# Expert blocks of tiles 0 to 2 run between the steps that project, normalise and route tile 3

## The chip, the cores and the metric

The kernel runs on one core of one Trainium2 chip. The metric is device time of one execution, in microseconds (us). Engines are named as in the profile: PE is TensorE (PEld its weight loads), DVE is VectorE, ACT is ScalarE, POOL is GpSimd, SP is SyncE, which here only issues DMAs.

## What is computed

Attention with rotary embedding and a causal mask over 2,048 tokens of 128 features (16 heads of 8), a residual and a layer norm; then a mixture of 8 experts, two per token, another residual and norm:

```python
x = _layernorm(x + attn(x))                       # x: [1, 2048, 128]
scores = softmax(xf @ gate_w.T)                   # 8 experts
_, sel = top_k(scores + expert_bias, 2)
order = argsort(sel_flat, stable=True)            # rows grouped by expert
routed = xf[order // 2] * top_scores[order][:, None]
h = silu(xe @ w1[e]) * (xe @ w3[e])               # hidden 352, per expert e
out = zeros_like(xf).at[order // 2].add(h @ w2[e])
x = _layernorm(x + out)
```

## The kernel before, in words

Queries are cut into four tiles of 512. The heads are taken in four groups, so attention has 16 steps (tile, group), and a step takes one **quad** per key block of 128: tile 3 has 4 steps of 16 quads, 160 quads in all (`QUADS`), numbered t. In a quad PE makes the scores of four heads (L1222, masked by L1227), ACT exponentiates them (L750) and PE weighs the values into the bank `acc` (L1246); ahead of it PE computes scores once more in another orientation (L1152) so that DVE can take their maxima (L903), which the softmax of later steps needs. ACT copies a finished step's sums to `osb` (L757).

Every engine runs its own instruction list in order, and semaphores join them. A table, `side_jobs()`, puts the small jobs of a finished tile at fixed quads of the following tile's attention: `heads` (transpose, divide), `attnT`, `proj` (output projection, residual), `stats`, `norm`, `normT`, `gate` (gate logits), `score`, `pick0`, `pick1` (top two), `rank` (PE counts rows per expert), `place0`, `place1` (destination row and weight), `scale` (weigh the rows by their score and scatter them to DRAM). PE's jobs share the bank `side` in the order of `JOB_NO`. For tile 3 no attention is left, and its jobs stand one after the other behind the last quad (`TAIL` more positions without a quad).

Then the experts. Rows lie in DRAM in one region per expert, in `xs_dram`. When all four tiles are routed, SP writes a block of zero rows at each expert's end (L498, 8 DMAs), DVE works out a table `blk_tab` of 39 blocks (`NBLK`) of 128 rows: each block's expert and first row (L1029 to L1051). The loop over blocks, by engine, for block j:

- SP loads the block's rows to one of four places (`PLACES`, L511), for j of 4 or more once rows j-4 are transposed (`f_xT_ready`) and their destinations kept.
- DVE copies the expert's `w1`, `w3` for block j+1 (`copy_weights`, L1059, 2 copies), then multiplies the two halves of block j (L1071).
- PE: `hidden_T(j, 0)` (up), `rows_T(j+1)` (L1300), `hidden_T(j, 1)` (gate, L1305), `down(j-1)` (L1315).
- ACT: silu of block j (L812), copy of the transposed rows j+1 (L799), copy out of j-1 (L805).
- POOL scatters the results of block j (L662) and keeps the destinations of block j+4 (L655).

At the end the expert rows are loaded back in token order, x1 is added and the second norm is done and stored.

## Time and profile before

| | us |
|---|---|
| median of 3 runs | 655.88 (653.36 to 659.4) |
| the profiled execution | 663.02 |
| its span (core's first to last instruction) | 661.2 |
| PE busy in the span | 560.6 (85%) |
| DVE busy | 479.5 (73%) |
| ACT busy | 377.4 (57%) |
| POOL busy | 163.8 (25%) |

The page's 40 slices are 16.5 us each. For PE and its clock (digits are tenths):

```profile
PE   5679889989889989999999998999999407999940
PEclk9969889999979999999999998999999756999975
```

PE is nearly full until the 31st slice, has a hole from the 32nd to the 34th (about 513 to 550 us) in which its clock is at half, and is full again until the 38th. The shares of the table are averages over stages with different limits.

### The profile page before, as it was taken

What the parts mean: (1) busy time and instruction counts of PE and PEld (TensorE: products, weight loads), DVE (VectorE), ACT (ScalarE), POOL (GpSimd) and SP (SyncE); (2) the same over time, 40 slices, a digit from 0 to 9 for tenths busy, and PEclk for the clock granted to TensorE, in tenths of its full rate; (3) what the DMA queues carried; (4) which work ended last, traced back from release to release, by engine and by line L of the source; (5) the groups of instructions that cost most, each with busy time, mean ns of one, the idle gap of its engine ahead of it and who ended that gap; (6) DMA issues with size and microseconds to landing.
All of it is one profiled execution on the core that took longest, in us unless ns stands there. A gap on an engine that the chain in (4) does not pass through costs nothing.

```text
span 661.2 us, 23059 instructions
## 1 busy us (share of the span) xinstructions
PE 560.6 (85%) x9534; PEld 339.2 (51%) x9534; DVE 479.5 (73%) x1094; ACT 377.4 (57%) x852; POOL 163.8 (25%) x250
## 2 busy tenths in 40 slices
PE   5679889989889989999999998999999407999940
PEld 2336345645446545455565463463433307999940
DVE  6968778889959899979989888889600352555525
ACT  2234337666547666667777675677899122444413
POOL 5725005010340010250000000610000042555645
PEclk9969889999979999999999998999999756999975
DMA  6533004010120101030101000000000021222233
GB/s 166 167 99 96 21 13 135 13 54 21 36 86 7 49 3 53 3 87 3 53 3 54 3 3 2 28 12 2 2 3 2 1 62 49 67 65 68 56 115 100
DMA packets 35252, 30.77 MB, mean 47 GB/s; under 512 B 4371, under 2 KB 32989, under 8 KB 35149
## 3 DMA queue, kind: packets, MB, share of 16 engines
q1 hardware_dynamic: 30336, 22.86, 12.1%
q0 software_dynamic: 2272, 4.72, 2.1%
q10 hardware_dynamic: 2540, 1.72, 0.9%
q8 instruction: 76, 1.25, 0.8%
q14 instruction: 28, 0.22, 0.1%
HBM read 12.80 MB, written 6.85 MB: 30 GB/s over the span
## 4 chain that ended last, share of the span: by engine, by line
PE 45%; DVE 19%; issue 16%; POOL 9%; SPq 3%; ACT 3%; DMA 3%; another core or an unknown queue 0%; POOLq 0%; ACTq 0%; DVEq 0%
PE bank L1246 13%; DVE mpart L903 12%; PE scoresT L1222 11%; PE bank L1152 9%; POOL expert_rows L662 6%; PE scoresT L1152 5%; ACT probs L750 1%; DMA xres<-in_L_attn_x 1%; POOL probs L655 1%; PE scoresT L1227 1%; PE bank L1187 1%; PE bank L1157 1%; POOL routed_rows L612 1%; DVE stats L917 1%; PE bank L1179 1%
## 5 line engine op out<-in xcount | busy, mean ns | idle before, releaser
L750 ACT ACTIVATE probs<-scoresT 128x512 f32<-128x512 f32 (+3 forms) x640 | 296.9, 550 | 125.8 <-PE scoresT L1222 63.7
L903 DVE TENSOR_REDUCE mpart<-bank 128x1 f32<-128x512 f32 (+3 forms) x432 | 247.8, 604 | 30.9 <-PE bank L1157 14.6
L1222 PE MATMUL scoresT<-QA,KA 110*32 110x512 bf16 (+3 forms) x2560 | 241.5, 352 | 5.4 <-ACT probs L750 3.6
L1152 PE MATMUL bank<-KA,QA 107*32 107x512 bf16 (+3 forms) x1728 | 174.2, 359 | 16.7 <-DVE mpart L903 11.8
L1246 PE MATMUL bank<-probs,vaug 128*9 128x512 f32 (+3 forms) x1280 | 153.0, 533 | 0.5 <-issue 0.3
L903 DVE TENSOR_REDUCE mpart<-scoresT 128x1 f32<-128x512 f32 (+1 forms) x208 | 125.8, 605 | 13.0 <-PE scoresT L1157 6.1
L1222 PEld LDWEIGHTS scoresT<-QA,KA 110*32 110x32 bf16 x2560 | 90.3, 96 | 72.8 <-ACT probs L750 36.0
L1152 PEld LDWEIGHTS bank<-KA,QA 107*32 107x32 bf16 x1728 | 60.1, 98 | 69.3 <-DVE mpart L903 44.4
L1152 PE MATMUL scoresT<-KA,QA 107*32 107x512 bf16 (+3 forms) x832 | 86.5, 357 | 7.9 <-DVE mpart L903 7.6
L1227 PE MATMUL scoresT<-mask_kq,identb 128*32 128x32 bf16 (+3 forms) x1024 | 69.4, 201 | 0.0
L590 POOL CAST msplit<-negm 128x16 bf16<-128x16 f32 x16 | 3.2, 198 | 266.4 <-DVE negm L910 266.4
L1305 PE MATMUL scoresT<-probs,late_use 128*128 128x128 f32 (+1 forms) x468 | 65.1, 282 | 0.4 <-ACT probs L799 0.4
L1305 PEld LDWEIGHTS scoresT<-probs,late_use 128*128 128x128 f32 (+1 forms) x468 | 58.4, 189 | 0.7 <-ACT probs L799 0.7
L1071 DVE TENSOR_TENSOR probs<-probs,scoresT 128x384 f32<-128x384 f32 x39 | 21.6, 554 | 40.8 <-ACT probs L812 25.5
L662 POOL DMA_INDIRECT expert_rows<-probs x39 | 40.5, 1039 | 37.2 <-ACT probs L805 36.9
L1227 PEld LDWEIGHTS scoresT<-mask_kq,identb 128*32 128x32 bf16 x1024 | 42.8, 97 | 10.8 <-issue 4.2
L1152 PEld LDWEIGHTS scoresT<-KA,QA 107*32 107x32 bf16 x832 | 29.1, 97 | 35.2 <-DVE mpart L903 25.3
L1157 PE MATMUL bank<-mask_qk,identb 128*32 128x32 bf16 (+3 forms) x692 | 46.8, 209 | 0.4 <-issue 0.3
L1246 PEld LDWEIGHTS bank<-probs,vaug 128*9 128x9 f32 x1280 | 35.3, 91 | 12.4 <-issue 0.6
L612 POOL DMA_INDIRECT routed_rows<-routed,r_slot x32 | 31.7, 991 | 21.7 <-ACT routed L789 12.9
L934 DVE RECIPROCAL recip<-bank 128x16 f32<-128x16 f32 x16 | 4.1, 254 | 41.8 <-PE bank L1187 41.5
L1315 PE MATMUL bank<-pro,probs 128*128 (+1 forms) x234 | 32.7, 275 | 0.1
(153 smaller groups left out, 503.3 us busy)
## 6 DMA issues: line engine op xcount, KB each, us to landing
KA<-late_use SPq DMA_DIRECT2D x27, 128.0 KB
QA<-pro SPq DMA_DIRECT2D x108, 32.0 KB
pro<-in_L_ffn_w SPq DMA_DIRECT2D x16, 176.0 KB, 2.4
probs<-routed_rows SPq DMA_DIRECT2D x39, 66.0 KB
pro<-const_cos_sin SPq DMA_DIRECT2D x8, 256.0 KB
pro<-expert_rows SPq DMA_DIRECT2D x4, 512.0 KB, 5.5
QA<-pro SPq DMA_DIRECT2D x18, 64.0 KB
xres<-in_L_attn_x SPq DMA_DIRECT2D x4, 256.0 KB, 7.8
```

The source lines that it names most:

```text
L612: pool.indirect_dma_start(xs_dram, bass.IndirectOffsetOnAxis(ap=r_slot[:, i % 2, b, k:k + 1], axis=0), routed[:, r, :], None).then_inc(sca ...
L662: pool.indirect_dma_start(yt_dram, bass.IndirectOffsetOnAxis(ap=f_dst[:, j % (2 * PLACES), 0:1].bitcast(I32), axis=0), f_out[:, j % PLACES ...
L750: nc.scalar.activation(probs[:, t % 2, hh, q0:QT], st[:, st_bank(m), q0:QT], ACT.Exp, scale=SCALE).then_inc(exp_done, 1)
L903: V.tensor_reduce(mpart[:, n % 4, c, bb * G + hh:bb * G + hh + 1], max_bank(k)[:, 0:w], X, ALU.max).then_inc(max_read, 1)
L1071: V.tensor_tensor(f_hT[:, j % 2].rearrange("p c q -> p (c q)"), f_silu[:, j % 2, :], f_gate[j % 2], ALU.mult).then_inc(f_h_done, 1)
L1152: last = M.matmul(dst[own, 0:w], QA[0:SPAN, h, bb * P + lane * STRIP:bb * P + (lane + 1) * STRIP], KA[0:SPAN, h, c * QT:c * QT + w], start ...
L1157: last = M.matmul(dst[own, w - P + lane * STRIP:w], identb[:, own], mask_qk[:, lane * STRIP:P], start=False, stop=True, skip_group_check=True)
L1222: last = M.matmul(dst[own, q0:QT], KA[0:ROWS, h, kb * P + lane * STRIP:kb * P + (lane + 1) * STRIP], QA[0:ROWS, h, q0:QT], start=True, sto ...
L1227: last = M.matmul(dst[own, q0:q0 + (lane + 1) * STRIP], identb[:, own], mask_kq[:, 0:(lane + 1) * STRIP], start=False, stop=True, skip_gro ...
L1246: last = M.matmul(acc[hh * 32:hh * 32 + C + 1, q0:QT], vaug[:, kb, hh * GROUPS + RESIDUES[g], :], probs[:, t % 2, hh, q0:QT], start=kb == ...
L1305: last = M.matmul(dst[0:n, c * P:(c + 1) * P], f_w[:, j % 2, k, c * P:c * P + n], f_xT[:, j % 2, :], start=True, stop=True)
L1315: last = M.matmul(f_out_bank[j % 2], f_hT[0:n, j % 2, c, :], w2[0:n, bass.ds(e, 1), c, :], start=c == 0, stop=c == FC - 1)
```

## The change

Blocks 0 to 15 (`FULL` = 16) take rows of tiles 0 to 2 alone. Each expert's region begins with the rows of tiles 0 to 2, and those of them that fill a block of 128 are final before tile 3 is routed; whatever the routing, at least 16 such blocks exist. A first table (`table`, pieces 0 to 3, at quads 116 to 119 of tile 3's attention) lists them; a second one (pieces 4 to 7) lists the other 23 blocks, which hold the rest. The jobs of tile 3 move to positions between the halves of the blocks: position 161 + 2j is in the middle of block j, 162 + 2j at its end. The buffers of the expert loop move to memory that is free by then, so that rows 0 to 3 are loaded during attention; `f_w` lies where the exponentials were and waits for the last quad. SP writes the zero rows behind the load of block 15, ahead of that of block 16.

```diff
+FULL = (TOPK * (T - QT) - E * (P - 1)) // P
-    for i in range(TILES):
+    for i in range(TILES - 1):
         t = FIRST_QUAD[GROUPS * (i + 1)]
+    for d, kind in enumerate(("attnT", "proj", "stats", "norm", "normT", "gate", "score", "pick0", "pick1", "rank", "place0", "place1")):
+        put(QUADS + 2 + d, kind, TILES - 1)
+    for r in range(BPT * TOPK):
+        put(QUADS + 14 + r, "send", r)
+    for d in range(TABLE_PIECES):
+        put(FIRST_QUAD[GROUPS * (TILES - 1)] + 20 + d, "table", d)
+        put(QUADS + 14 + d, "table", TABLE_PIECES + d)
...
             sp.wait_ge(tab_done, 1)
-            sp.wait_ge(spares_written, 16)
-            sp.wait_ge(pads_written, 16 * E)
-            sp.wait_ge(scattered, 16 * BLOCKS * TOPK)
+            sp.wait_ge(rounded, 4 * TILES)
+            sp.wait_ge(scattered, 16 * (BLOCKS - BPT) * TOPK)
             for j in range(NBLK):
+                if j == FULL:
+                    sp.wait_ge(pad_first_ready, 1)
+                    for e in range(E):
+                        row = sp.value_load(pad_first[0:1, e:e + 1], min_val=0, max_val=E * CAP - P)
+                        sp.dma_start(xs_dram[bass.ds(row, P), :], padrow[:, e, :]).then_inc(pads_written, 16)
+                    sp.wait_ge(tab_done, 2)
+                    sp.wait_ge(spares_written, 16)
+                    sp.wait_ge(pads_written, 16 * E)
+                    sp.wait_ge(scattered, 16 * BLOCKS * TOPK)
...
             for j in range(NBLK):
                 if j + 1 < NBLK:
                     copy_weights(j + 1)
+                for kind, n in JOBS.get(QUADS + 1 + HALVES * j, []):
+                    job(kind, n)
                 dve.wait_ge(f_silu_done, j + 1)
...
                 V.tensor_tensor(f_hT[:, j % 2]..., ALU.mult).then_inc(f_h_done, 1)
+                for kind, n in JOBS.get(QUADS + 2 + HALVES * j, []):
+                    job(kind, n)
```

PE, ACT and POOL have the same two calls in their loops. POOL's `norm` (the inverse square root) stands behind its scatter of block 0, and its eight sends stand two by two behind the scatters of blocks 5 to 8. ACT's eight copies of tile 3's weighed rows, one `scale` job before, are spread likewise.

PE's list behind the last weighing of values, before the change (L1187 to L1203 are heads, attnT, proj, normT, gate and rank of tile 3; L1300 is `rows_T`):

```order
L1246 MATMUL bank<-probs,vaug 9x128 x4
L1187 MATMUL bank<-ident,osb 128x128 x4
L1189 MATMUL bank<-ident,attn 128x128 x4
L1191 MATMUL bank<-w_o,attnT 128x128 x4
L1193 MATMUL bank<-ident,xres 128x128 x4
L1195 MATMUL bank<-gw,late_use 128x8 x4
L1198 MATMUL bank<-r_mask,tri 128x32
```

The same place after (L1369 is `rows_T`, L1374 `hidden_T`, L1256, L1258, L1260 are heads, attnT and proj):

```order
L1315 MATMUL bank<-probs,vaug 9x128 x4
L1369 MATMUL bank<-ident,pro 128x128
L1374 MATMUL scoresT<-pro,probs 128x128 x2
L1374 MATMUL scoresT<-pro,probs 96x128
L1369 MATMUL bank<-ident,pro 128x128
L1256 MATMUL bank<-ident,osb 128x128 x4
L1374 MATMUL scoresT<-pro,probs 128x128 x2
L1374 MATMUL scoresT<-pro,probs 96x128
L1258 MATMUL bank<-ident,attn 128x128 x4
L1374 MATMUL scoresT<-pro,probs 128x128 x2
L1374 MATMUL scoresT<-pro,probs 96x128
```

The first block's matmuls stand right behind attention, with heads between its halves and attnT behind it.

DVE around block 4, after the change (L1119 and L1123 are `copy_weights(5)`, L1014 to L1018 pick0, L1138 the product of block 4, the rest pick1):

```order
L1119 TENSOR_LOAD blk_tab
L1119 ISA x2
L1123 ISA
L1123 COPY probs<-pro 128x352
L1123 ISA
L1123 COPY probs<-pro 128x352
L1014 TENSOR_REDUCE r_one<-r_biased 128x4
L1015 TENSOR_TENSOR r_tmp<-r_biased,r_one 128x32
L1016 SCALAR_TENSOR_TENSOR r_tmp<-r_tmp,iota_e 128x32
L1017 TENSOR_REDUCE r_one<-r_tmp 128x4
L1018 TENSOR_TENSOR r_hot<-iota_e,r_one 128x32
L1138 TENSOR_TENSOR probs<-probs,scoresT 128x384
```

Before the change, DVE had pick0 and pick1 in one run, with no copy and no product between them.

SP where the load of block 15 ends and the zero rows begin, after the change (the second group of four rows repeats eight times, then comes the load of block 16):

```order
L521 TENSOR_LOAD blk_tab
L521 ISA x2
L526 ISA
L526 DMA pro<-routed_rows 128x132
L514 TENSOR_LOAD pad_first
L514 ISA x2
L515 ISA
L515 DMA routed_rows<-padrow 128x132
```

Before the change these eight stood ahead of all 39 loads, and they now stand between the sixteenth and the seventeenth.

ACT around blocks 3 and 4, after the change (L846 silu, L832 rows, L787 the exponential of the gate logits, L838 copy out):

```order
L846 ACTIVATE probs<-scoresT 128x384
L832 ACTIVATE pro<-bank 128x128
L787 ACT_TABLE_LOAD
L787 ACTIVATE r_exp<-r_shift 128x32
L838 ACTIVATE probs<-bank 128x128
L846 ACT_TABLE_LOAD
L846 ACTIVATE probs<-scoresT 128x384
```

Two loads of ACT's function table are new, one on each side of that exponential.

## Rows read from the trace of the kernel before

**Rows 1.** Windows: busy time by engine, number of instructions, clock granted, DMA.

```profile
520.00:530.00 10.00, 2.99 (x12) 2.49 (x12) 4.40 (x25) 0.83 (x2) 1.17 (x2) 0.58 0.00 1
540.00:560.00 20.00, 10.64 (x67) 10.38 (x68) 4.64 (x13) 3.47 (x11) 6.69 (x11) 0.61 0.22 61
560.00:580.00 20.00, 20.00 (x182) 20.00 (x182) 11.17 (x29) 8.71 (x28) 11.50 (x20) 1.00 0.25 69
```

**Rows 2.** Timeline (start, length in us) of tile 3's tail jobs.

```profile
514.10 0.60 ACT L757 ACTIVATE osb<-bank 128x512 f32<-128x512 f32 x1 [0.53 <-PE bank L1246]
...
519.41 0.88 DVE L917 BATCH_NORM_STATS2 stats<-late_use 128x6 f32<-128x128 f32 x4
...
520.98 1.04 POOL L581 TENSOR_TENSOR rstd<-var_eps,minus_half 128x4 f32<-128x4 f32 x1 [44.93 <-DVE var_eps L922]
...
522.06 1.12 DVE L954 TENSOR_SCALAR xres<-late_use,mv,rstd 128x128 f32<-128x128 f32 x4 [1.16 <-POOL rstd L581]
...
525.03 1.87 PE L1195 MATMUL bank<-gw,late_use 128*128 128x8 f32 x8 [0.69 <-ACT late_use L777]
...
535.99 1.28 ACT L792 ACT_TABLE_LOAD   x1
```

**Rows 3.** Timeline of DVE: first and last of score to pick1, and of the table.

```profile
527.65 0.19 DVE L968 TENSOR_REDUCE r_one<-r_exp 128x4 f32<-128x32 f32 x1 [0.17 <-ACT r_exp L780]
...
531.00 0.19 DVE L984 TENSOR_TENSOR r_mask<-r_hot 128x32 bf16<-128x32 f32 x1
...
533.60 0.16 DVE L1030 SCALAR_TENSOR_TENSOR n_f<-iota_e,r_base 128x8 f32<-128x8 f32 x1
...
539.08 0.18 DVE L1051 TENSOR_SCALAR blk_tab<-blk_f 128x39 int32<-128x39 f32 x1
```

**Rows 4.** Timeline of the expert loop: rows_T(3), and one block from 581.58.

```profile
556.94 0.27 PE L1300 MATMUL bank<-ident,probs 128*128 128x128 f32 x1
...
581.58 0.83 PE L1305 MATMUL scoresT<-probs,late_use 128*128 128x128 f32 x6
...
581.93 0.59 DVE L1059 COPY late_use<-pro 128x352 f32 x2 [0.21 <-issue]
...
582.34 1.05 POOL L662 DMA_INDIRECT expert_rows<-probs  x1 [0.86 <-ACT probs L805]
...
582.45 0.49 ACT L812 ACTIVATE probs<-scoresT 128x384 f32<-128x384 f32 x1 [0.39 <-issue]
...
583.28 0.56 DVE L1071 TENSOR_TENSOR probs<-probs,scoresT 128x384 f32<-128x384 f32 x1 [0.75 <-ACT probs L812]
...
583.69 0.83 PE L1305 MATMUL scoresT<-probs,late_use 128*128 128x128 f32 x6
```

**Rows 5.** Timeline of the zero rows, tile 3's last scatter and the first block's rows.

```profile
534.72 8.12 SPq L498 DMA_DIRECT2D routed_rows<-padrow  x8
...
542.74 0.96 POOL L612 DMA_INDIRECT routed_rows<-routed,r_slot  x1 [0.30 <-issue]
544.01 0.96 POOL L612 DMA_INDIRECT routed_rows<-routed,r_slot  x1 [0.30 <-issue]
...
548.91 0.19 POOL L655 COPY probs<-probs 128x1 int32<-128x1 int32 x1 [3.94 <-DMA probs<-routed_rows]
```

**Rows 6.** Chain of waits: SP reads the first block's row number.

```profile
546.36 0.27 SPq L506
```

**Rows 7.** Windows, as rows 1, where PE has short holes.

```profile
400.00:405.00 5.00, 3.57 (x44) 1.46 (x48) 4.47 (x12) 2.90 (x6) 0.00 (x0) 0.71 0.01 3
405.00:410.00 5.00, 4.23 (x64) 1.88 (x60) 3.42 (x10) 2.16 (x4) 0.00 (x0) 0.95 0.00 0
521.00:522.00 1.00, 0.00 (x0) 0.00 (x0) 0.00 (x0) 0.00 (x0) 1.00 (x1) 0.78 0.00 0
```

**Rows 8.** Line L757 (starts of the copy ending a step): steps 11, 12, 13.

```profile
L757 ACT ACTIVATE osb<-bank x1: 628/628/628, 353.4 to 353.4; 128x512 f32<-128x512 f32 x1
...
L757 ACT ACTIVATE osb<-bank x1: 597/597/597, 403.1 to 403.1; 128x512 f32<-128x512 f32 x1
...
L757 ACT ACTIVATE osb<-bank x1: 628/628/628, 447.6 to 447.6; 128x512 f32<-128x512 f32 x1
```

More of the change, by code:

```diff
@@ L212, in side_jobs @@
         put(t, "product", j)
-    assert max(jobs) < QUADS + TAIL
+    assert max(jobs) <= QUADS + HALVES * FULL
     order = {"shift": 0, "heads": 1}
@@ L218 @@
 JOBS = side_jobs()
-BANKLESS = ("stats", "norm", "score", "pick0", "pick1", "place0", "place1", "scale")
+BANKLESS = ("stats", "norm", "score", "pick0", "pick1", "place0", "place1", "scale", "send", "table")
 JOB_NO = {j: c + AHEAD // (G * BPT) for c, j in enumerate(j for t in sorted(JOBS) for j in JOBS[t] if j[0] not in BANKLESS)}
@@ L624, in _ @@
             pool.wait_ge(xT_ready, TILES)
-            for t in range(QUADS + TAIL):
+            for t in range(QUADS + 1):
                 for n in range(STEPS):
@@ L655, in keep_destination, with tail_jobs @@
                 nc.gpsimd.tensor_copy(f_dst[:, j % (2 * PLACES), 0:1].bitcast(I32), f_in[:, j % PLACES, D:D + 1].bitcast(I32)).then_inc(f_dst_kept, 1)
+            def tail_jobs(t):
+                for kind, i in JOBS.get(t, []):
+                    if kind == "norm":
+                        inv_sqrt(i)
+                    if kind == "send":
+                        send(TILES - 1, i)
+            route(TILES - 1)
             for j in range(PLACES):
                 keep_destination(j)
+            tail_jobs(QUADS + 1)
+            tail_jobs(QUADS + 2)
             for j in range(NBLK):
+                tail_jobs(QUADS + 1 + HALVES * (j + 1))
                 pool.wait_ge(f_out_copied, j + 1)
@@ L741, in _, with jobs @@
             shift(0)
-            for t in range(QUADS + TAIL):
+            def jobs(t):
+                for kind, i in JOBS.get(t, []):
+                    if kind == "shift":
+                        shift(i)
+                    if kind == "attnT":
+                        act.wait_ge(side_ready, JOB_NO[kind, i] + 1)
+                        nc.scalar.activation(attnT[:], side[:].rearrange("p (b q) -> p b q", b=BPT), ACT.Copy).then_inc(side_read, 1)
+                    if kind == "normT":
+                        act.wait_ge(side_ready, JOB_NO[kind, i] + 1)
+                        if is_last(i):
+                            act.wait_ge(tab_done, 1)
+                        nc.scalar.activation(x1T, side[:].rearrange("p (b q) -> p b q", b=BPT), ACT.Copy).then_inc(side_read, 1)
+                    if kind == "gate":
+                        act.wait_ge(r_shifted, i + 1)
+                        nc.scalar.activation(r_exp[:], r_shift[:], ACT.Exp).then_inc(r_exped, 1)
+                    if kind == "send":
+                        b, k = i // TOPK, i % TOPK
+                        act.wait_ge(r_placed, TILES)
+                        act.wait_ge(pool_const, 2)
+                        act.wait_ge(scattered, 16 * BPT * TOPK * (TILES - 1))
+                        nc.scalar.activation(routed[:, i, 0:D], xres[:, (TILES - 1) * BPT + b, :], ACT.Identity,
+                                             scale=r_gate[:, b, k:k + 1]).then_inc(rows_scaled, 1)
+            for t in range(QUADS + 1):
                 if t < QUADS:
@@ L768, in _ @@
                     round_second(TILES - 1, 1)
-                for kind, i in JOBS.get(t, []):
-                    if kind == "shift":
-                        shift(i)
-                    if kind == "attnT":
-                        act.wait_ge(side_ready, JOB_NO[kind, i] + 1)
-                        nc.scalar.activation(attnT[:], side[:].rearrange("p (b q) -> p b q", b=BPT), ACT.Copy).then_inc(side_read, 1)
-                    if kind == "normT":
-                        act.wait_ge(side_ready, JOB_NO[kind, i] + 1)
-                        nc.scalar.activation(x1T, side[:].rearrange("p (b q) -> p b q", b=BPT), ACT.Copy).then_inc(side_read, 1)
-                    if kind == "gate":
-                        act.wait_ge(r_shifted, i + 1)
-                        nc.scalar.activation(r_exp[:], r_shift[:], ACT.Exp).then_inc(r_exped, 1)
-                    if kind == "scale" and is_last(i):
-                        act.wait_ge(r_placed, i + 1)
-                        act.wait_ge(pool_const, 2)
-                        if i:
-                            act.wait_ge(scattered, 16 * BPT * TOPK * i)
-                        for b in range(BPT):
-                            for k in range(TOPK):
-                                nc.scalar.activation(routed[:, b * TOPK + k, 0:D], xres[:, i * BPT + b, :], ACT.Identity,
-                                                     scale=r_gate[:, b, k:k + 1]).then_inc(rows_scaled, 1)
+                jobs(t)
             nc.scalar.activation(act_scratch[:], minus_half[:, 0:1], ACT.Silu)
@@ L807, in _ @@
             copy_rows_T(0)
+            act.wait_ge(pv_done, QUADS)
             for j in range(NBLK):
@@ L1326, in _ @@
                     rows_T(j + 1)
+                for kind, n in JOBS.get(QUADS + 1 + HALVES * j, []):
+                    job(kind, n)
                 pe.wait_ge(f_w_copied, 2 * j + 2)
@@ L1332, in _ @@
                     down(j - 1)
+                for kind, n in JOBS.get(QUADS + 2 + HALVES * j, []):
+                    job(kind, n)
             down(NBLK - 1)
```

124 lines of the change are left out of this document (78 added, 46 removed).

## Prediction

> **What bounds the kernel now.** I read the page's 40 slices first, then windows over the last 160 us, then the timeline of that part. Attention ends when ACT copies the last sums, at 514.1 [rows 2]. PE then has 3.0 us of work in 10 at a granted clock of 0.58, and in 540 to 560 a mean clock of 0.61; from 560 on it is busy without a gap at 1.00 [rows 1]. The hole is one serial chain over all engines: tile 3's jobs, DVE's single file of small linked operations (score to pick1 from 527.65 to 531.19, the table from 533.60 to 539.26 [rows 3]), eight scatters, the last at 544.01 and 1.27 apart [rows 5], SP's reading of a row number at 546.36 [rows 6], and rows on hand at 548.9 [rows 5]. Nothing else runs meanwhile, so this hole is time of the program.
>
> The expert loop that follows is bound by PE. Call S(j) the moment when PE begins the up half of block j. S runs at 2.11 a block (581.58 to 583.69 [rows 4]): 19 passes of 0.111, six for each of up, gate and down and one for the transpose. The transpose that starts at 556.94 stands 0.67 (six passes) behind S(2), so S(2) = 556.27. In such a block DVE spends 0.59 on weights, 0.56 on the product and 0.2 of "issue" [rows 4], thus 1.35 to 1.4 of 2.11, and has 0.7 left. The first two blocks ran at half clock.
>
> **What the change removes.** PE can start block 0 when attention ends. ACT still copies the sums (0.60), loads the silu table (1.28) [rows 2], runs its dummy and the copy of the rows (about 0.5 together, by the 0.49 of its largest block operation [rows 4]): S(0) = 514.1 + 2.5 = 516.6. At 2.11 a block S(2) would be 520.8, against 556.27: 35.4 gained, if nothing else cost anything.
>
> **What the jobs cost between the blocks.** On PE the jobs of tile 3 are short: heads and attnT about 0.5 each, proj 0.95, normT 0.5, gate 0.95 (its 1.87 was at half clock [rows 2]), rank 0.35: together 3.7. On DVE they are not: heads 0.6, proj 0.7, stats 1.57 (519.41 to 520.98), norm 1.12 [rows 2], gate 0.55, score and both picks 3.55, rank and places 1.85, and the second table about 5.0, a little under the 5.66 of the old one since it has 23 blocks and not 39 [rows 3]. That is 15 us in blocks 0 to 8, where DVE has 9 x 0.7 = 6.3 free. So DVE takes over as the bound of this stretch, and I followed both engines in their own order.
>
> *Blocks 0 to 2.* Up and gate of blocks 0 and 1 (4 x 0.67), two transposes, heads, attnT and proj put the end of gate(1) at 516.6 + 4.85 = 521.5. Behind it PE has down(0), up(2), a transpose, gate(2), down(1): 2.8, until 524.3. Then it must have x1 for normT. DVE has the product (0.56), stats (1.57); POOL takes up the inverse square root (1.04 [rows 2]) only behind its scatter of block 0, about 1.05, and a kept destination [rows 4, 5], at 524.1; DVE's norm (1.12) ends at 526.3. PE waits 2.0.
>
> *Blocks 3 to 5.* NormT, up(3), a transpose, the gate job and gate(3) follow, 2.9 in all, until 529.2 (ACT's copy of x1, 0.6, lies beside up(3)). From there DVE has product, score 0.9, weights 0.8, pick0 1.1, product, pick1 1.57: 5.8, until 535.0. PE has 3.55 of work until rank, which needs pick1: it waits 2.3. ACT's two new table loads (1.28 each) end before 531.6 and its silu before 532.1, while DVE reaches that product at 532.9: hidden here, by 0.8.
>
> *Blocks 5 to 9.* From 535.0 DVE has four times weights and product (1.35 to 1.4 each), rank, places and table: 12.4, until product(8) at 547.4; down(8) ends 0.67 later. PE's work in it is 9.4 or so, it waits 2.4 or so at weights and products. S(10) = 548.1, that is 31.5 after S(0), where 10 blocks alone take 21.1: 10.4 lost (3.7 PE's jobs, 6.7 waits). Before, S(10) was 556.27 + 8 x 2.11 = 573.15. Gain so far 25.05. Bounds for the loss: 3.7, if the waits vanish in the two-deep buffers, and 15, if each DVE operation stands alone on the path.
>
> **SP at block 16.** Rows 16 can be fetched only when eight zero rows are written, which SP begins behind the load of block 15, and that load waits for the transpose of rows 11, inside block 10, at 548.8. Then 0.4 until the load is out, 1.1 until the first zero row, 7.9 from the first to the last (8.12 for all eight [rows 5]), about 2.0 for landing (the load of a block's rows, of the same size, takes no less than the 2.55 next named, with its reading), 0.35 for the waits, and 2.55 from the reading of a row number at 546.36 [rows 6] to rows on hand at 548.91 [rows 5]: 14.3 in all, at 563.1. PE wants them 5 blocks (10.55) behind 548.8, at 559.35. It waits 3.75, whatever slowed it earlier. Queued behind are all later loads, but SP's 1.1 a load is faster than PE's 2.11. Bounds: 1.7 (landing at once), 6 (another 2 for DMAs beside POOL's scatters). POOL's scatters of tile 3 (8 x 1.27) lie beside blocks 6 to 9; the last ends near 555 and lands before the zero rows. POOL is then three blocks late, within its four places, and wins back 0.5 a block. Gain 21.3.
>
> **The clock.** A wait of 3.75 is about as long as the one in which the clock fell in the tail (within the microsecond from 521, which shows 0.78 [rows 7]; PE had nothing to do from before the stats at 519.41 [rows 2]). A short hole at 401 was followed by 3.4 us at half (0.71 and 0.95 over two windows of 5 [rows 7]), which is 1.7 lost. I take one such episode after block 15 (1.7) and 1.0 for one, partly hidden by DVE, before it; bounds 0 and 6 (three half-clock stretches of 3.4 and some, or one longer: the 0.61 over 540 to 560 [rows 1] is half clock until 555.6, 6.6 behind PE's start). Gain 18.6.
>
> **The early table.** Pieces 0 to 3 add some 4.6 us of DVE work (four linked operations of 0.2, then 9, 4 and 8, by rows 3) in quads 116 to 119, where DVE sets the pace with PE. Step 12, with seven jobs of tile 2, took 49.7; step 13, with fewer, 44.5 [rows 8]: 5.2 for 5.6 of DVE and 3.3 of PE. If PE's part counts in full, a third of DVE's does: 1.6; I take 2.0, bounds 0 and 4.6. Gain 16.6.
>
> The tail behind the last block (load back, norm, store) is unchanged. **Sum** against the profiled span: 661.2 - 35.4 + 10.4 + 3.75 + 2.7 + 2.0 = 644.6. The profiled execution (663.0) was above the median of the runs (655.9); taking the same difference off the median gives 639.3, say 639.5.
>
> **Rivals.**
> *The jobs hide.* The waits of 6.7 and SP's 3.75 come to a quarter, no clock episode, early table 1: gain 35.4 - 3.7 - 2.6 - 1 = 28.1, time 628. For it: the buffers are two deep everywhere; against: 15 us of DVE work against 6.3 free.
> *The clock falls in several of the short waits.* Five waits of 0.5 to 2.3 in 30 us, PE under 80% busy; 5 more than my 2.7: 644.5.
> *ACT's table switches.* The trace shows 1.28 for a load with the next operation right behind (535.99 to 537.28 [rows 2]). If each switch cost another 1.4 of an emptied pipeline, which would show as a pause before the next function, silu(4) would end at 534.9 and not 532.1, 2.0 behind DVE's need, and the time were 641.5. The Trainium skill, "ScalarE: Activation LUTs", section "What ACT_TABLE_LOAD costs", gives 1283 ns for the load, as here, and 1380 ns of drain, about 2.66 us for a switch; by it the sum is this rival's.
> *POOL is held off by DVE.* A scatter beside DVE's copies takes 1.05 [rows 4], one without 0.96 [rows 5]. If each send or scatter in blocks 5 to 9 waited for a whole DVE copy (0.59), 12 of them, 7 us, POOL would exhaust the places and hold ACT's copies out: 4 more, 643.5. The Trainium skill, "SBUF — State Buffer", on the shared port pair, says that DVE in a two-port mode and GpSimd exclude each other for a whole instruction; the trace shows 0.09 a scatter.
> *Slower.* PE at half clock through blocks 0 to 15: 2.11 more on each of 16, 33.8, of which 10.4 + 3.75 is already counted: 19.6 more, 659. It decides from 16.6 on, about 13 blocks at half clock. Against: behind the hole at 401 the clock was back at 1.00 in 3.4 us [rows 7], with PE less busy than here.
> *The change doesn't do what it says.* Block 0 waits for something of tile 3 after all (no such wait stands in PE's, SP's or DVE's order): 656.
>
> **Chances.** Forecast (640 give or take 5) 0.47; jobs hide 0.2; clock 0.12; table switches 0.08; POOL 0.07; slower 0.03; nothing 0.03. The low end is the second case, 628; the high end adds clock and POOL, 639.5 + 5 + 4 and a little of the early table: 651. A measurement of this kernel can tell about 1% from no change: faster than 649.3 has 0.88, within 1% 0.08, slower 0.04.
>
> **What would show it.** Right: the first up half 2 to 3 us behind the last weighing of values; a first stretch of ten blocks of about 31 us with PE waiting for `x1_done` and for `r_mask`, DVE over 90% busy from block 3 to 8; a wait of 3 to 4 us for routed rows at block 16 with the clock falling behind it; 2.11 a block afterwards; attention ending 2 us later than 514.1. Wrong: PE held instead by ACT's silu behind a table load, by POOL's places, or by a clock at half in more than 10 us of the stretch; attention later by over 4 us; block 16 without a wait.

## The result, and the profile after

| | before | after | ratio |
|---|---|---|---|
| median of the runs beside each other, us | 655.09 (653.36 to 659.4, 4 runs) | 648.79 (646.72 to 652.72, 4 runs) | 0.987, 95% interval 0.982 to 0.991 |
| profiled execution, us | 663.02 | 647.46 | |
| its span | 661.2 | 645.6 | |

The change makes the kernel 1.3% faster: 6.3 us by the medians, 8.6 by the ratio. Forecast were 16.4 us and 639.5. The time lies in the range, near its slow end; the direction is right and the size about twice what came.

The spans differ by 15.6, but 8.2 of that arose ahead of anything that the change touches: step 11 ends at 353.4 in the profile of before [rows 8] and here at 345.2, and in all other profiles of this study between 344.4 and 349.9. So positions are compared below from points that both kernels have: the end of a step, and the end of attention, which is the start of ACT's last copy of sums (514.1 before [rows 2], 509.56 after).

PE and its clock in the page's 40 slices of 16.1 us, after:

```profile
PE   5789879989899999999999998899999887899930
PEclk9859999999999999999999998999999879989975
```

The hole of the 32nd to 34th slice is gone. What is left is a shallow dent: PE at 7 to 8 tenths from the 32nd to the 35th slice (about 500 to 565 us), with the clock down in some of them.

Windows over the stretch in which the jobs of tile 3 now lie between the blocks, and over the one around block 16 (columns: busy time and count of PE, PEld, DVE, ACT, POOL; then granted clock, DMA share, GB/s):

```profile
509.00:520.00 11.00, 8.77 (x67) 8.37 (x68) 4.99 (x16) 4.66 (x12) 0.29 (x1) 0.84 0.08 21
520.00:530.00 10.00, 7.92 (x44) 7.73 (x43) 4.73 (x21) 3.52 (x8) 3.22 (x5) 0.66 0.11 28
530.00:540.00 10.00, 9.51 (x75) 9.18 (x74) 7.05 (x35) 4.47 (x12) 3.63 (x7) 0.82 0.15 40
540.00:550.00 10.00, 7.12 (x47) 6.58 (x46) 7.40 (x33) 4.15 (x14) 8.30 (x11) 0.86 0.24 68
562.00:570.00 8.00, 3.60 (x19) 3.48 (x18) 1.41 (x5) 1.04 (x3) 1.34 (x3) 0.64 0.19 44
```

Before, this stretch had PE at 3.0 us in 10 and a clock of 0.58 to 0.61 [rows 1]. Now PE is busy 7.1 to 9.5 us in 10, yet at a clock of 0.66 to 0.86: part of that busy time is the same work done at half clock. Summed over windows of 1 us (twice what each lacks to 1.00), 17.1 us of the first 45 behind the end of attention ran at half clock, and 6.8 of the next 25. DVE is at 4.7 to 7.4 us in 10, where the forecast had over 9 for blocks 3 to 8.

PE's timeline of after: the matmuls that open block 0, x1's transpose, the rank job, two blocks that open late, rows 11 and rows 16 (columns: start, duration, operation, and the idle time before it with what ended it):

```profile
511.89 0.93 PE L1374 MATMUL scoresT<-pro,probs 128*128 128x128 f32 x6 [2.14 <-ACT pro L832]
...
523.31 1.11 PE L1262 MATMUL bank<-ident,xres 128*128 128x128 f32 x4 [2.08 <-DVE xres L990]
...
535.22 0.19 PE L1267 MATMUL bank<-r_mask,tri 128*128 128x32 bf16 x1 [0.49 <-DVE r_mask L1020]
...
542.53 0.90 PE L1374 MATMUL scoresT<-pro,probs 128*128 128x128 f32 x6 [1.09 <-issue]
...
546.92 1.39 PE L1374 MATMUL scoresT<-pro,probs 128*128 128x128 f32 x6 [1.41 <-issue]
...
551.41 0.27 PE L1369 MATMUL bank<-ident,pro 128*128 128x128 f32 x1
...
566.52 0.47 PE L1369 MATMUL bank<-ident,pro 128*128 128x128 f32 x1 [4.40 <-DMA pro<-routed_rows]
```

Block 0 begins 2.33 behind the end of attention. PE waits 2.08 for x1, and 0.49 for `r_mask`. The transpose of rows 11 (551.41, inside block 10) stands 41.85 behind the end of attention where the forecast had 34.7, and 35.7 with its clock term. Rows 16 are transposed 15.11 later, with a wait of 4.40, at half clock (0.47 for what takes 0.27 at full clock).

What held rows 16 stands in SP's timeline of after, the load of rows 15, the eight zero rows, the loads behind them:

```profile
548.70 3.50 SPq L526 DMA_DIRECT2D pro<-routed_rows  x2
552.96 8.25 SPq L515 DMA_DIRECT2D routed_rows<-padrow  x8
564.57 2.65 SPq L526 DMA_DIRECT2D pro<-routed_rows  x3
```

And step 13, in which the early table lies, ends at 443.1 where step 12 ended at 394.9: 48.1, against 44.5 before [rows 8]. The copy of the sums that ends it, in the view of line L811 of after (durations in ns, first and last start, shape):

```profile
L811 ACT ACTIVATE osb<-bank x1: 632/632/632, 443.1 to 443.1; 128x512 f32<-128x512 f32 x1
```

### The profile page after: what moved, and what is told of

Its sections match the earlier page's. It is cut to its first block, busy times and chain, and to the rows that moved or that the text cites. A ratio compares the mean times of both kernels' runs of the same rounds, so it can differ in the third digit from the quotient of the medians.

```text
span 645.6 us, 23104 instructions
## 1 busy us (share of the span) xinstructions
PE 562.8 (87%) x9534; PEld 344.8 (53%) x9534; DVE 479.1 (74%) x1121; ACT 379.3 (59%) x854; POOL 163.0 (25%) x251
## 4 chain that ended last, share of the span: by engine, by line
PE 45%; DVE 20%; issue 10%; POOL 8%; ACT 7%; SPq 5%; DMA 3%; ACTq 0%; POOLq 0%; DVEq 0%
PE bank L1315 14%; DVE mpart L939 13%; PE scoresT L1291 11%; PE bank L1221 9%; POOL expert_rows L692 6%; ACT probs L804 5%; PE scoresT L1221 5%; SPq L441 2%; DMA QA<-pro 1%; DMA xres<-in_L_attn_x 1%; PE bank L1256 1%; PE scoresT L1296 1%; POOL pro L674 1%; DVE stats L953 1%; PE bank L1226 1%
## 5 line engine op out<-in xcount | busy, mean ns | idle before, releaser
L1315 PE MATMUL bank<-probs,vaug 128*9 128x512 f32 (+3 forms) x1280 | 150.9, 528 | 0.2
L939 DVE TENSOR_REDUCE mpart<-scoresT 128x1 f32<-128x512 f32 (+1 forms) x208 | 125.7, 605 | 10.5 <-PE scoresT L1226 5.8
L1374 PE MATMUL scoresT<-pro,probs 128*128 128x128 f32 (+1 forms) x468 | 69.6, 293 | 4.6 <-issue 2.5
L1374 PEld LDWEIGHTS scoresT<-pro,probs 128*128 128x128 f32 (+1 forms) x468 | 62.2, 199 | 5.1 <-issue 2.8
L692 POOL DMA_INDIRECT expert_rows<-probs,pro x39 | 39.7, 1019 | 75.4 <-ACT probs L838 73.1
L1123 DVE COPY probs<-pro 128x352 f32 x78 | 23.8, 347 | 38.6 <-issue 35.4
L1221 PEld LDWEIGHTS scoresT<-KA,QA 107*32 107x32 bf16 x832 | 28.9, 96 | 35.6 <-DVE mpart L939 25.9
L1138 DVE TENSOR_TENSOR probs<-probs,scoresT 128x384 f32<-128x384 f32 x39 | 21.6, 554 | 31.0 <-ACT probs L846 17.7
L1388 PE MATMUL bank<-pro,probs 128*128 (+1 forms) x234 | 35.0, 289 | 0.5 <-DVE probs L1138 0.4
```

What stands on the lines that cost most here:

```text
L692: pool.indirect_dma_start(yt_dram, bass.IndirectOffsetOnAxis(ap=f_dst[:, j % (2 * PLACES), 0:1].bitcast(I32), axis=0), f_out[:, j % PLACES ...
L939: V.tensor_reduce(mpart[:, n % 4, c, bb * G + hh:bb * G + hh + 1], max_bank(k)[:, 0:w], X, ALU.max).then_inc(max_read, 1)
L1123: V.tensor_copy(f_w[:, j % 2, k, :], w[:, bass.ds(e, 1), :].rearrange("p e f -> p (e f)")).then_inc(f_w_copied, 1)
L1221: last = M.matmul(dst[own, 0:w], QA[0:SPAN, h, bb * P + lane * STRIP:bb * P + (lane + 1) * STRIP], KA[0:SPAN, h, c * QT:c * QT + w], start ...
L1315: last = M.matmul(acc[hh * 32:hh * 32 + C + 1, q0:QT], vaug[:, kb, hh * GROUPS + RESIDUES[g], :], probs[:, t % 2, hh, q0:QT], start=kb == ...
L1374: last = M.matmul(dst[0:n, c * P:(c + 1) * P], f_w[:, j % 2, k, c * P:c * P + n], f_xT[:, j % 2, :], start=True, stop=True)
```

## The experiments

All are edits of the changed kernel (e10 is the kernel itself once more). Each batch has its own runs of before (medians 656.64 for e1 to e4, 654.82 for e5 to e8, 659.75 for e9 and e10, 655.45 for e11 and e12), so versions are compared by their ratio to it. The other columns are from the one profiled execution of each: length of step 13; rows 11 and rows 16, the start of PE's transpose of those rows behind the end of attention; the end, from the end of attention to that of the span; and the time at half clock in the first 45 and the next 25 us.

| kernel | ratio (95% interval) | step 13 | rows 11 | rows 16 | end | half clock |
|---|---|---|---|---|---|---|
| before | 1 | 44.5 | | | 147.1 | 34.1 / 0 |
| after | 0.987 (0.982 to 0.991) | 48.1 | 41.85 | 56.96 | 136.0 | 17.1 / 6.8 |
| e10, after again | 0.985 (0.981 to 0.990) | 47.4 | 38.34 | 53.49 | 132.2 | 6.8 / 3.4 |
| e1, table later | 0.986 (0.981 to 0.990) | 43.6 | 38.36 | 54.26 | 132.7 | 6.8 / 3.4 |
| e2, zero rows earlier | 0.974 (0.970 to 0.979) | 48.4 | 38.54 | 49.08 | 126.1 | 6.8 / 0 |
| e3, unread matmuls | 0.980 (0.974 to 0.986) | 47.4 | 37.25 | 52.03 | 129.2 | 3.4 / 0 |
| e4, numbers ahead | 0.986 (0.981 to 0.990) | 48.5 | 37.64 | 52.87 | 132.5 | 6.8 / 6.8 |
| e5 = e1 + e2 + e4 | 0.970 (0.967 to 0.972) | 43.6 | 38.18 | 48.95 | 126.2 | 6.8 / 0 |
| e6 = e5 + unread matmuls | 0.967 (0.963 to 0.970) | 43.6 | 35.61 | 46.21 | 123.5 | 0 / 0 |
| e12, e6 again | 0.963 (0.960 to 0.965) | 44.7 | 35.65 | 46.20 | 123.4 | 0 / 0 |
| e7 = e5 without a table switch, one run | | 44.3 | 37.63 | 48.46 | 125.7 | 6.8 / 0 |
| e8, jobs spread | 0.974 (0.970 to 0.977) | 43.6 | 33.85 | 50.42 | 127.7 | 3.4 / 0 |
| e9, spread less | 0.963 (0.960 to 0.967) | 43.6 | 31.43 | 47.81 | 125.0 | 0 / 0 |
| e11, e9, zero rows later | 0.967 (0.965 to 0.970) | 44.7 | 31.43 | 46.87 | 125.9 | 0 / 3.4 |

**e1, the early table where DVE is less loaded.** The four pieces move from quads 116 to 119 to quads behind the last task of maxima of step 15.

```diff
-        put(FIRST_QUAD[GROUPS * (TILES - 1)] + 20 + d, "table", d)
+        put(MAX_QUAD[STEPS - 1] + 3 + d, "table", d)
```

> The four pieces of the first table move from quads 116 to 119, where DVE takes maxima all the time, to quads 141 to 144, where no maximum is left; nothing else changes. Theory A (the table delays attention, because DVE sets the pace there with PE): step 13 (the copy ending step 12 to the one ending step 13) took 44.5 us before the change and 48.2 in the changed kernel; it comes back to 44.5 give or take 0.3, step 14 keeps its 37.9, and the time falls by 3.7 us, ratio to the kernel before near 0.981. Theory B (the 3.7 us are a clock episode or chance): step 13 stays above 47 and the ratio stays at 0.987.

Step 13 fell to 43.6, and steps 14 and 15 stayed at 37.9 and 28.6: the pieces are hidden where they are now. Line L811 in e1:

```profile
L811 ACT ACTIVATE osb<-bank x1: 628/628/628, 440.2 to 440.2; 128x512 f32<-128x512 f32 x1
```

The step before ended at 396.5 there. Over all profiles step 13 has 47.4 to 48.5 (mean 48.0 of five) with the pieces in it and 43.6 to 44.7 (mean 44.0 of eight) without: they cost 4.0, twice what was forecast. The ratio of e1 alone doesn't show it: 0.981 was expected and 0.986 came, with an interval of half a per cent to either side, where 4.0 us are 0.6%.

**e2, the zero rows two at a time, ahead of the loads of blocks 12 to 15.**

```diff
-                if j == FULL:
...
-                    sp.wait_ge(pad_first_ready, 1)
-                    for e in range(E):
+                if FULL - 4 <= j < FULL:
+                    if j == FULL - 4:
+                        sp.wait_ge(pad_first_ready, 1)
+                    for e in range(2 * (j - FULL + 4), 2 * (j - FULL + 5)):
```

> SP writes two of the eight blocks of zero rows ahead of each of the loads of blocks 12 to 15, in place of all eight behind the load of block 15. Theory A (PE's wait of 4.4 us for the rows of block 16 is SP's queue): the wait is gone or under 0.5 us, the clock does not fall behind it, and from the transpose of rows 11 to that of rows 16 it takes 10.6 us and not 15.1; the time falls by 6 us (4.4 and some 2 of half clock), ratio near 0.977. Theory B (the wait is tile 3's scatters, whose last is issued at 554.4, or the second table): the transpose of rows 16 is still late by 3 us or more, and the ratio stays above 0.984.

SP's timeline of e2, two rows of it:

```profile
538.26 1.86 SPq L515 DMA_DIRECT2D routed_rows<-padrow  x2
540.93 0.36 SPq L526 DMA_DIRECT2D pro<-routed_rows  x1
```

and PE's transpose of rows 16 in e2, which has no wait left in front of it:

```profile
557.90 0.27 PE L1369 MATMUL bank<-ident,pro 128*128 128x128 f32 x1
```

Rows 16 follow rows 11 by 10.54, which is 5 blocks of 2.11. The end comes 6.1 earlier than in e10, whose clock pattern up to rows 11 is as long: 4.6 are the chain (15.15 less 10.54), 1.7 the half clock that followed the wait, less 0.2 at rows 11. PE's wait at block 16 was for SP's zero rows. SP itself still waits behind them in e2, 2.2 for the landing of tile 3's last scatter, and PE feels nothing of it; that is the bound that comes next.

**e3, unread matmuls in PE's waits.** 17 matmuls of bf16, 128 x 256, ahead of block 0, 17 ahead of the normT job, 21 at blocks 7 to 9 and 36 ahead of rows 16 write to a bank that nobody reads.

```diff
+WARM = {"first": 17, ("end", 2): 17, ("up", 8): 8, ("up", 9): 10, ("down", 7): 3, ("rows", 16): 36}
...
+                for _ in range(n):
+                    M.matmul((side if read else maxbank[1])[:, 0:256], identb[0:ROWS, :], KA[0:ROWS, 0, 0:256], start=True, stop=True, skip_group_check=True)
```

> PE gets matmuls that nobody reads (128x256, bf16, into a free bank) in its waits: 17 ahead of block 0, 17 ahead of normT, 8 and 10 ahead of the up halves of blocks 8 and 9, 3 ahead of down of block 7, 36 ahead of the transpose of rows 16. Theory A (the clock falls because PE waits, and half clock is most of the 7 us by which blocks 0 to 9 took longer than forecast): the granted clock stays at 1.00 from the end of attention to block 16, S(10) - S(0) falls from 38.9 to 33 or 34 us, the wait at block 16 is the same or longer by what PE gained, as it hangs on SP from the transpose of rows 11; time lower by 6 to 8 us in all, ratio 0.975 to 0.978. Theory B (the stretch is bound by DVE and ACT, at either clock): clock at 1.00, but S(10) - S(0) stays above 37 and the ratio above 0.983.

The clock fell once in the first 45 us, behind the wait for `r_mask` (1.90 here), which has no filler; not behind the filled ones. PE's row of it:

```profile
534.76 0.19 PE L1268 MATMUL bank<-r_mask,tri 128*128 128x32 bf16 x1 [1.90 <-DVE r_mask L1021]
```

The end is at 129.2, against 132.2 in e10, with all waits still there, though filled: a part of what waits cost is the clock behind them. The ratio, 0.980, misses the 0.975 to 0.978 that was expected, and its interval overlaps that of after.

**e4, the expert's number two blocks ahead.** DVE reads block j+2's number from `blk_tab` behind the product of block j, instead of in front of the copies of its weights.

```diff
-                e = dve.value_load(blk_tab[0:1, 0, j:j + 1], min_val=0, max_val=E - 1)
+                e = numbers[j]
...
+                if j + 2 < NBLK:
+                    load_number(j + 2)
```

> DVE reads the expert number of block j+2 right behind the product of block j, ahead of the jobs at the end of block j, and not behind them. Theory A (the reading costs 0.77 us where linked operations stand ahead of it and only 0.21 behind the product, so it is a part of the stretch's length): the pauses of 0.77 us ahead of the copies of blocks 5, 7, 8, 9 go to about 0.2 in the trace and S(10) - S(0) falls by 1.5 to 2.5 us, ratio near 0.983. Theory B (the pause is hidden by other waits): S(10) - S(0) within 0.7 us of 38.9.

In DVE's timeline of after the reading stands as a pause before a block's copies, 0.77 long behind a chain of short linked operations and 0.21 behind the copies and product of a block:

```profile
538.49 0.65 DVE L1123 COPY probs<-pro 128x352 f32 x2 [0.77 <-DVE r_gate L1036]
...
546.48 0.60 DVE L1123 COPY probs<-pro 128x352 f32 x2 [0.77 <-DVE blk_f L1081]
...
550.66 0.59 DVE L1123 COPY probs<-pro 128x352 f32 x2 [0.21 <-issue]
```

e4 and e2 have as much half clock in front of rows 11: 37.64 against 38.54, 0.9 gained. In e5, at the pattern of e1, it is only 0.2. That is a small gain at best. The ratio shows none (0.986, where 0.983 was expected), and 6.8 of half clock behind rows 16 took more.

**e5, the three together.**

> The edits of e1, e2 and e4 together: first table at quads 141 to 144, zero rows spread over the loads of blocks 12 to 15, expert numbers read ahead. If they cost what they cost alone and lie behind one another on one path (4.5 us in step 13, 4.5 and 2 to 3 of half clock at block 16, 1 in blocks 0 to 9), step 13 takes 43.6, the transpose of rows 16 is 10.6 behind that of rows 11, end of attention to end of the span takes 125 to 126 us (136.0 in the changed kernel), and the ratio to the kernel before is 0.965 to 0.968. If what one gives another takes back, the ratio is that of e2 alone, 0.974.

The ratio is 0.970, 11 us less than after (0.987 to 0.970, of 655), and not the 0.965 to 0.968 that was expected. In the profile the gains of e1 and e2 stand beside each other: step 13 takes 43.6, and the end is at 126.2, as in e2 alone. So nothing of e4 is left to see in the end, and by ratio e5 isn't clearly apart from e2 (0.967 to 0.972 and 0.970 to 0.979).

**e6 and e12, e5 with unread matmuls in PE's waits up to block 9** (63 of them).

```diff
+WARM = {"first": 17, ("end", 2): 17, ("up", 8): 4, ("up", 9): 8, ("down", 7): 3, ("rank", 5): 14}
```

> e5_three with the unread matmuls in PE's waits: 17 ahead of block 0, 17 ahead of normT, 14 ahead of rank (which the first try had left bare, and behind whose wait of 1.9 us the clock fell), 4, 3 and 8 in blocks 8 and 9. Theory A (half clock in blocks 0 to 9 costs a third to a half of its length): no microsecond of the 45 behind the end of attention at half clock, the transpose of rows 11 at 35.5 to 36.5 us behind that end (41.85 in the changed kernel with 17 us at half clock, 37.25 with 3.4, 37.6 with 6.8 and numbers ahead), ratio 0.003 to 0.006 below that of e5_three. Theory B (DVE's single file bounds the stretch, PE's clock only fills its waits): rows 11 above 37.0 and the ratio that of e5_three.

> The kernel of e6 once more, on the same chip as e11: the first time no microsecond behind attention was at half clock, rows 11 came at 35.6, rows 16 at 46.2 and the span ended 123.5 us behind the end of attention, ratio 0.967 (0.963 to 0.970). If the unread matmuls hold the clock and it was not chance, there is again at most one short stretch at half clock, and the four numbers repeat within 0.5 us and 0.004.

Windows of e6 from the end of attention (507.9) on:

```profile
508.00:518.00 10.00, 9.62 (x84) 8.82 (x83) 5.61 (x21) 4.99 (x12) 1.13 (x2) 1.00 0.09 23
518.00:528.00 10.00, 9.34 (x81) 8.49 (x80) 6.37 (x25) 5.62 (x12) 4.53 (x7) 1.00 0.15 42
528.00:538.00 10.00, 9.67 (x91) 8.93 (x89) 8.16 (x43) 4.43 (x15) 4.70 (x8) 1.00 0.19 54
538.00:548.00 10.00, 9.55 (x82) 8.87 (x81) 7.40 (x24) 4.34 (x16) 8.00 (x12) 1.00 0.40 109
```

The clock stays at 1.00, and rows 11 come at 35.61 instead of 38.18, in e12 at 35.65. By ratio the gain over e5 isn't apart from nothing in e6 (intervals 0.967 to 0.972 and 0.963 to 0.970), in e12 it is, if across batches. With e9 this is the lowest ratio of all: e12 has 630.54 us, against 655.45 for before beside it.

**e7, no table switch for tile 3.** e5 with a plain copy in place of the exponential of the gate softmax in tile 3. It leaves the softmax out there, so tile 3's rows go to other experts; it was run once, for its profile.

```diff
-                        nc.scalar.activation(r_exp[:], r_shift[:], ACT.Exp).then_inc(r_exped, 1)
+                        nc.scalar.activation(r_exp[:], r_shift[:], ACT.Copy if is_last(i) else ACT.Exp).then_inc(r_exped, 1)
```

> e5_three, with tile 3's exponential of the gate logits replaced by a copy, so that ACT loads no table between blocks 0 and 9; this leaves the softmax of the gate out for tile 3, whose rows go to other experts, in the same number of operations. If the two table loads (1.28 us each) are hidden beside DVE, the products of blocks 3 and 4 and the start of rank move by less than 0.5 us against e5_three. If they are on the path, score starts 1 us or more earlier behind the gate job and the transpose of rows 11 comes 1.3 to 2.6 us earlier.

Rows 11 stand at 37.63, in e4, which has both switches and the same clock pattern, at 37.64. The switches are hidden. ACT's timeline of after shows why:

```profile
526.42 1.28 ACT L787 ACT_TABLE_LOAD   x1
527.91 0.23 ACT L787 ACTIVATE r_exp<-r_shift 128x32 f32<-128x32 f32 x1 [0.21 <-DVE r_shift L996]
...
530.52 1.28 ACT L846 ACT_TABLE_LOAD   x1
531.81 0.49 ACT L846 ACTIVATE probs<-scoresT 128x384 f32<-128x384 f32 x1
```

The silu begins 0.01 behind the load's end, and the first load is over before DVE delivers `r_shift`.

**e8 and e9, the jobs spread out.** In e8 the jobs get one or two free positions between them, the scatters begin four later, and a piece of the second table comes every second position; the zero rows go ahead of the loads of blocks 13 to 15.

```diff
-    for d, kind in enumerate(("attnT", "proj", "stats", "norm", "normT", "gate", "score", "pick0", "pick1", "rank", "place0", "place1")):
+    for d, kind in ((2, "attnT"), (3, "proj"), (4, "stats"), (6, "norm"), (8, "normT"), (10, "gate"), (11, "score"), (12, "pick0"), (13, "pick1"),
+                    (15, "rank"), (16, "place0"), (17, "place1")):
...
-        put(QUADS + 14 + r, "send", r)
+        put(QUADS + 18 + r, "send", r)
-        put(QUADS + 14 + d, "table", TABLE_PIECES + d)
+        put(QUADS + 18 + 2 * d, "table", TABLE_PIECES + d)
```

e9 spreads less, with the zero rows as in e2 and unread matmuls ahead of block 0 and of rank:

```diff
+WARM = {"first": 17, ("rank", 6): 10}
...
+    for d, kind in ((2, "attnT"), (3, "proj"), (4, "stats"), (5, "norm"), (7, "normT"), (8, "gate"), (9, "score"), (10, "pick0"), (11, "pick1"),
+                    (13, "rank"), (14, "place0"), (15, "place1")):
...
+        put(QUADS + 16 + r, "send", r)
+        put(QUADS + 17 + 2 * d, "table", TABLE_PIECES + d)
```

> e5_three with tile 3's jobs further apart: norm a half block later, normT one block, rank two blocks later than in the changed kernel, the sends at halves 18 to 25 and the second table's pieces at every other half from 18; zero rows ahead of the loads of blocks 13 to 15. Theory A (PE waits because a job's predecessor has half a block's time, about 1 us, where its chain takes 3 and more): PE's waits for x1 (2.1 us) and for the mask (0.5 to 1.9) go below 0.5 each, as do those for weights in blocks 8 and 9, the clock stays at 1.00, rows 16 come 3 to 5 us earlier than in e5_three, ratio 0.960 to 0.963. Theory B (what counts is DVE's total work, 15 us in any order): the waits move, rows 16 within 1 us of e5_three. Against both: scatters end later (half 25 is the middle of block 12), and if they are not landed by then PE waits at block 16.

> e5_three with a smaller shift of the jobs than in e8: norm stays, normT moves to the middle of block 3, rank to that of block 6, the sends one block later (halves 16 to 23), the second table's pieces at every other half from 17, the row numbers of the zero rows are copied right behind place1; unread matmuls only ahead of block 0 (17) and of rank (10). Theory (waits of PE go where a job gets its predecessor's time, and the end is set by whichever is later, PE's blocks or POOL's scatters, which took 14 us for eight in e8): no wait for x1, rows 11 at 34.5 to 35.5 us behind the end of attention (35.6 in e6, 38.2 in e5), the last scatter before 43 us, no wait at block 16, rows 16 at 45 to 46; ratio 0.963 to 0.967, e6 having 0.967. Against it: if POOL's places or kept destinations hold the loads of blocks 12 to 15 already one block of delay, rows 16 come at 48 or later and the ratio is above 0.969, as in e8.

Both reach rows 11 earlier than all others, 33.85 and 31.43, less than the 34.7 of the forecast, and lose it again before rows 16. PE's timeline of e8 shows it waiting three times for loaded rows (14, 15 and 16):

```profile
547.87 0.33 PE L1379 MATMUL bank<-ident,pro 128*128 128x128 f32 x1 [1.69 <-DMA pro<-routed_rows]
551.12 0.33 PE L1379 MATMUL bank<-ident,pro 128*128 128x128 f32 x1 [0.55 <-DMA pro<-routed_rows]
...
555.48 0.33 PE L1379 MATMUL bank<-ident,pro 128*128 128x128 f32 x1 [1.61 <-DMA pro<-routed_rows]
```

The ratios, 0.974 and 0.963, were expected at 0.960 to 0.963 and 0.963 to 0.967: e8 stands above e5, e9 below it. Two things could stand behind the waits: SP with three or four DMAs per block at 1.1 each (zero rows and a load), or POOL with the last scatter of tile 3, for which the load of block 16 waits. e11 tells them apart: the zero rows move behind more of the loads, and POOL's list stays.

**e11, e9 with the zero rows ahead of the loads of 14, 15 and 16.**

```diff
+PADS_BEFORE = {14: range(0, 2), 15: range(2, 5), 16: range(5, 8)}
...
-                if FULL - 4 <= j < FULL:
+                if j in PADS_BEFORE:
```

> e9_mild with SP's list in another order: loads 12 and 13 first, 2 zero rows, load 14, 3 zero rows, load 15, 3 zero rows, load 16; in e9 the loads of blocks 12 to 15 stood behind the zero rows, SP took 1.1 us for each of the twelve, and PE lost 3.5 us in blocks 12 to 15 and 2.2 and 0.7 at the transposes of rows 15 and 16. Theory A (POOL's eight scatters bind block 16: in e9 the last started 42.6 us behind the end of attention and rows 16 came 5.2 later): no waits before the transpose of rows 16, that one still at 47.3 to 48.3, ratio that of e9. Theory B (SP binds): rows 16 at 44.5 to 46, ratio 0.003 lower than that of e6 on the same chip.

The wait for rows 15, 2.20 in e9, went (they come at 41.79 instead of 44.58); that for rows 16 grew to 2.81, and rows 16 gained only 0.94. POOL's last scatter of tile 3 and PE's transpose of rows 16 in e11:

```profile
547.84 1.05 POOL L634 DMA_INDIRECT routed_rows<-routed,r_slot  x1 [0.30 <-issue]
```

```profile
553.12 0.33 PE L1382 MATMUL bank<-ident,pro 128*128 128x128 f32 x1 [2.81 <-DMA pro<-routed_rows]
```

SP's zero rows held rows 15. Block 16 hangs on POOL's last scatter, which is used 5.3 behind its issue, and the list of SP's waits in e11 shows that it came last, behind the landing of the zero rows:

```profile
SPq L523 <- DMA routed_rows<-routed,r_slot: 3.4, 1, 3.4
SPq L522 <- DMA routed_rows<-padrow: 1.3, 1, 1.3
```

(Columns: total, number of times, longest, in us.) The first row is SP's wait for tile 3's scatters, which e9 has with 3.5 and e8 with 2.9. In after, SP waited 2.5 there for the zero rows and for no scatter. An earlier last scatter wasn't tried. Behind PE's wait the clock fell for 3.4 us, which cost the rest; e12 in the same batch is half a per cent faster.

**e10, the changed kernel again.**

> The changed kernel once more, unaltered. Its first profile had half clock for 17 us of the 45 behind attention, the three other kernels with the same jobs in that place (e1, e2, e4) 7 us each. If the long stretch is chance, this profile shows 3 to 10 us, the transpose of rows 11 at 37.5 to 39 us behind the end of attention (41.85 in the first), and a span from that end of 131 to 134 us (136.0); step 13 takes 48.1 and the wait at block 16 is 4 to 5 us again. If it belongs to the kernel, all three repeat as in the first. The ratio is 0.983 to 0.989 either way.

The ratio repeats. The profile doesn't in one thing: it has 6.8 us at half clock up to rows 11, not 17.1, and rows 11 at 38.34. Windows of e10:

```profile
510.00:520.00 10.00, 8.12 (x56) 7.97 (x57) 4.84 (x15) 3.99 (x11) 0.11 (x1) 0.83 0.09 23
520.00:530.00 10.00, 7.69 (x66) 7.16 (x65) 6.25 (x28) 6.09 (x13) 4.79 (x7) 1.00 0.15 42
530.00:540.00 10.00, 8.10 (x65) 7.86 (x63) 6.75 (x35) 3.11 (x10) 3.51 (x6) 0.83 0.10 27
```

So the long stretch of 520 to 540 in the first profile doesn't belong to the kernel, while both profiles have some half clock there.

## Why the prediction was right and wrong

**Right.** Block 0 starts 2.33 behind the end of attention (forecast 2.5), with the sums, the table load and the copy in front of it as listed. PE waits 2.08 for x1 (2.0). At block 16 it waits for the zero rows, as e2 shows. Blocks behind are 2.11 apart. These signs of being right came. Others didn't: ten blocks took 38.9 (after) and 35.3 (e10) instead of 31, and attention ended 4.6 earlier than before and not 2 later (8.2 earlier up to step 11, 3.6 longer in step 13). One sign of being wrong, half clock in more than 10 us of the stretch, came in after (17.1) and not in e10 (6.8).

**The clock, forecast 1.0 up to block 9.** Without half clock, rows 11 come at 35.6 (e6, e12), and 0.2 to 0.9 later with the number read as in after (e5, e4): 35.8 to 36.5. In e10 they stand at 38.34, in after at 41.85. So, by this estimate, half clock up to there cost 1.8 to 2.5 in the one and 5.3 to 6.0 in the other, where the forecast took one partly hidden episode; e10 has two, and after still more. Between the two, 10.3 us more of it cost 3.5, a third of a us for each; that the rest is hidden because DVE and ACT keep their own pace is likely but not shown. In after this is the largest miss. The wait for `r_mask` shows it too: 2.3 were forecast, e3 has 1.90, and in after it is 0.49, since PE came late itself. The rival in which the clock falls in several of the short waits (644.5) was the better account of this term, and the forecast gave it 0.12.

**The work of blocks 0 to 9, forecast 10.4 lost.** 35.8 to 36.5 for rows 11 is 11.7 to 12.4 lost, with S(0) as measured: 1.3 to 2.0 more. DVE was not over 90% busy there, but at 4.7 to 7.4 us in 10 in after and, behind the first 10 us, 6.4 to 8.2 in e6. One part of the rest are pauses, which don't count as busy: a reading of the expert's number was booked at 0.2 of "issue" [rows 4]; behind linked short operations it takes 0.77, and there several readings of blocks 4 to 9 stand. But DVE also waited for others in after, longest for PE's gate logits:

```profile
527.46 0.19 DVE L995 TENSOR_REDUCE r_one<-bank 128x4 f32<-128x32 f32 x1 [3.40 <-PE bank L1264]
```

So DVE wasn't the sole bound of the stretch, as the forecast had it. e11 shows that the order of the jobs counts too: with the same jobs further apart, and no half clock up to there in either, rows 15 come at 41.79, in e6 at 44.04. DVE is busy 29.8 us in both up to there. So about 2.2 of what blocks 0 to 14 lost was the spacing of the jobs and not DVE's total, if the 36 unread matmuls that e6 has more cost nothing themselves. Two of the forecast's own sums are off besides: the terms of DVE in blocks 3 to 5 add up to 5.5 and not 5.8, and PE's work in blocks 5 to 9 is 10.0 by the same prices, not 9.4.

**The early table, forecast 2.0.** It costs 2.9 (e10) to 3.6 (after) against the one profile of before, 4.0 by the means with and without it. That a third of DVE's time counts on top of PE's was the wrong step: nearly all of the 4.6 us lay on the path, the upper bound of the text. The slack in steps with seven jobs of tile 2 had been read from a difference of two unlike steps [rows 8].

**SP at block 16, forecast 3.75.** 4.40 measured, since the chain from rows 11 to rows 16 took 15.1 and not 14.3 (e1 has 15.9, with a wait of 5.19). Of the clock behind it, 1.7 was forecast, and 1.7 (e10) to 2.0 (after) was lost: from rows 16 to the end of the span they have 78.7 and 79.0, e2 without half clock there 77.0.

**The account.** The forecast had 128.5 from the end of attention to the end of the span (147.1 - 35.4 + 10.4 + 3.75 + 2.7). Measured in after: 136.0, which is 6.15 more up to rows 11, 0.8 in the chain and 0.5 behind it. In e10: 132.2 (2.6, 0.85 and 0.2 more). With the table's 1.6 and 0.9 more than forecast, 16.6 becomes 7.5 and 12.0. Their mean, about 9.8, is near what the two ratios say (0.987 of 655.09 is 8.6 less, 0.985 of 659.75 is 9.7 less). Every term that missed was too low. The time still lies in the range because its slow end held room for a rival that didn't come, POOL held off by DVE (4 us); that part is luck.

**Rivals.** Jobs hide: no, the wait at block 16 alone is 4.4, where that case had 2.6 for all waits. Table switches: no, by e7. The Trainium skill, "ScalarE: Activation LUTs", section "What ACT_TABLE_LOAD costs", has 1283 ns for the load, which the trace shows as 1.28, and 1380 ns of drain, of which the rows above show nothing (0.01 from load to silu, and 0.02 from the copy ahead of the load to the load). POOL held by DVE: scatters beside DVE's copies took 0.95 to 1.11 in after, so no; POOL became a bound only in e8, e9 and e11, where its sends stand later in the list and 1.27 apart, not by DVE. Half clock through blocks 0 to 15: no, 17.1 us of the 45 at most. Block 0 waiting for tile 3: no, it starts 2.33 behind attention.

## What to carry to other kernels

Filling a serial tail with other work gives back less than the tail's length: count the clock behind each wait that remains, above all where several of a microsecond or two follow one another, and try unread matmuls in them. Small DMAs with addresses read at run time cost their queue over a microsecond each, so a batch of them belongs in front of several loads, not in front of one. Before work is put into a stage bound by two engines at once, price it in full, and look for a step where one of them has time.
